# A graph layer block on one core: a shorter list of work before the first gather table, keys and values inside two windows

## The chip, the core and the metric

The kernel runs on one core of a Trainium2 chip. Its engines are PE (matrix products, with PEld for the loading of weights), DVE (vector), ACT (activations), POOL (which issues the gathers) and SP (which issues the plain DMAs). The metric is the device time of one execution in microseconds (us); where several runs are shown, their median.

## The reference

Per node there are 256 features; there are 6250 nodes and 200000 edges, sorted by target node. What is computed, cut to what matters here:

```
xn = layernorm(x)
# gnn, twice: h = LN(t) @ W.T;  t = t + relu(segment_sum(h[row] * dis[row]*ew*dis[col], col) + b)
#   dis = rsqrt(deg), deg = segment_sum(ew, col) with a self loop of weight 1 per node
# mix (linear attention over all nodes):
K, Q = elu(xn @ Wk) + 1, elu(xn @ Wq) + 1;  v = xn @ Wv
KV = einsum('shd,shv->hdv', K, v);  msg = (Q KV) / (Q . sum K)
msg = LN(msg @ Wm);  r = xn + LN(relu(concat(xn, msg) @ W1) @ W2)
x = x + gnn(xn) @ Wp.T + bp + r
x = x + experts(LN(x))            # 8 experts, the 2 best of a gate are kept
```

So the first gnn layer needs, before its first gather, the table of all rows `h * dis`, and with it every node's degree. The mixer needs KV, a sum over all nodes, before its first message.

## The kernel before

Nodes are handled in 49 windows (W) of 128 rows. Layer 1 and layer 2 of the gnn each run over the 49 windows; layer 1 carries the mixer of the same window along, layer 2 the projection and the experts of the window two places back. In a window, edges come in columns of 128. Thirty-one own columns (OWN) and one shared column make 32 messages (8 pieces of 4): POOL gathers 128 rows of the table (`gs`) per column, DVE writes a scatter matrix `ss`, and PE multiplies the two into `acc`. Columns beyond these are rest columns: each goes from DVE (index) to POOL (gather `gr`) to PE in turn. POOL's instructions stand in a fixed order: own columns of window w, the first 8 of window w+1 (16 in layer 2), the rest columns of w.

Every engine runs its own list of instructions in order, and semaphores hold it where it needs another's result. Nothing is scheduled at run time.

The part ahead of layer 1, the prologue, goes like this. DVE finds which columns touch which window, splits the edge weights into three bf16 parts, writes the table of column ranges `tab` (L651 to L699), scales the weights and takes row statistics (L722 to L742). Then comes a loop over the 49 tiles of 128 nodes. ACT writes the normalised rows (L469); SP stores them in `xn_d`; PE transposes them once and multiplies the transpose by Wk, Wv and W6; DVE and ACT make elu(k)+1, v and h; PE adds K times v into two banks. In the same loop the degrees of a tile are counted: DVE writes one-hot matrices of target node and of weight (L757, L759, L767), and PE multiplies 33 columns of them (and the rest columns, L775 to L779) into a bank. Table entries reach an engine's registers by loads from `tab` (L240). After the loop DVE takes the roots of all 196 degree columns, SP spreads them to `dis`, DVE scales 28 and ACT 21 row tiles of h, SP stores them in `h1_d` in blocks of 7, and SP releases POOL with `table1` (L321) when all are stored.

In layer 1 a window's mixer goes query (q), heads (K V by query), merge, hidden, out, between the pieces of messages; its layer norms are chains of small DVE operations (L586 to L604). Layer 2 starts when `table2` (L352) is set.

Of the kernel before, what the change touches and what calls it, by code (L numbers as in the profile page):

```python
# [24 lines left out]
P = 128  # L25
# [11 lines left out]
LO_MIN = 3  # L37
DEG = OWN + 2
# [20 lines left out]
H_ACT = 4 * XG  # L59
RSQRT_BITS = 0x5F3759DF  # L60
NEWTON = 3
LN_LINKS = 5 + 3 * NEWTON
WEIGHT_LOADS = 20
N_CONSTS = 17
# [3 lines left out]
class Chain:  # L68


    def __init__(self, eng, sem, per, turn):
        self.eng, self.sem, self.per, self.turn, self.n = eng, sem, per, turn, 0

    def link(self, ins):

        self.n += 1
        ins.then_inc(self.sem, 1)
        self.eng.wait_ge(self.sem, self.turn * self.per + self.n)


def gps_kernel(nc, x, src_cols, dst_cols, ew_cols, dst_rows, vecs, W6T, W7T, WpT, Wq, Wk, Wv, Wm, W1, W2,
               ln_cols, mix_cols, Wg, bg, eW, eb1, eb2, out):
    with ExitStack() as ctx:
# [15 lines left out]
        xn_d = nc.dram_tensor("xn_d", [(W + 1) * P, D], F32).ap()  # L99
# [63 lines left out]
        xn_keep = sb("xn_keep", [P, D])  # L163
# [15 lines left out]
        acc = bank[0][:, 0:D]  # L179

        def wide(b):
            return bank[b][:, 0:D]
# [6 lines left out]
        drow_i = flat_gs[:, 0:RB * P].bitcast(I32).rearrange("p (b e) -> p b e", b=RB)  # L189
        drow_f = flat_gs[:, RB * P:2 * RB * P].rearrange("p (b e) -> p b e", b=RB)  # L190
        assert 2 * RB * P <= (SLOTS - 1) * D
# [26 lines left out]
        ew_parts = tail.take(NCOL * PARTS, BF16).rearrange("p (c a) -> p c a", a=PARTS)  # L218
# [7 lines left out]
        oh_node = [room.take(DEG * QN, BF16).rearrange("p (c n) -> p c n", n=QN) for _ in range(2)]  # L226
        oh_q = room.take(DEG * Q, BF16).rearrange("p (c q) -> p c q", q=Q)
        oh_w = [room.take(DEG * PARTS * Q, BF16).rearrange("p (c a q) -> p c a q", a=PARTS, q=Q) for _ in range(2)]
# [35 lines left out]
        def _(sp):  # L264
# [3 lines left out]
            sp.dma_start(drow_i, dst_rows).then_inc(s["rows_in"], 16)  # L268
# [21 lines left out]
            for table, b in ((xn_d, W), (h1_d, 0), (h1_d, W + 1), (h2_d, W + 1), (x1_d, W), (r_d, 0)):  # L290
                sp.dma_start(rows(table, b), zero_tile[:, :]).then_inc(s["blank_out"], 16)


            def tile(t, b):
                r0 = sp.snap(t * P) if not isinstance(t, int) else t * P
                sp.wait_ge(s["xn_done"], t + 1)
                sp.dma_start(xn_d[bass.ds(r0, P), :], t_b[b][:, :]).then_inc(s[f"xn_out{b}"], 16)

            tile(0, 0)
            with sp.Fori(0, (W - 1) // 2) as p:  # L300
                tile(2 * p + 1, 1)
                tile(2 * p + 2, 0)

            sp.wait_ge(s["dis_set"], 1)
            for q in range(Q):
                sp.dma_start(dis[q * QN:(q + 1) * QN, 1:W + 1], dis_q[:, q, :]).then_inc(s["dis_in"], 16)

            for n in range(W // XG):
                mine = n % 2 == 0
                g = n // 2 if mine else H_ACT // XG + n // 2  # L310
                sp.wait_ge(s["h_dve" if mine else "h_act"], (n // 2 + 1) * XG)
# [4 lines left out]
            sp.wait_ge(s["blank_out"], 16 * 6)  # L316
            sp.wait_ge(s["kv_acc"], W)
            sp.wait_ge(s["h1_out"], 16 * (W // XG))
            for b in range(2):
                sp.wait_ge(s[f"xn_out{b}"], 16 * ((W + 1 - b) // 2))  # L320
            sp.sem_inc(s["table1"], 1)  # L321
            sp.dma_start(hself[:, :], rows(h1_d, 1)).then_inc(s["self_in"], 16)
            sp.dma_start(u1[:, :], rows(xn_d, 0)).then_inc(s["xn_in"], 16)
            with sp.Fori(0, W) as w:
                here, after, after2 = sp.snap(w * P), sp.snap((w + 1) * P), sp.snap((w + 2) * P)
                piece = sp.snap(w * EW_STEP)
                sp.wait_ge(s["ew_low"], w)
                sp.dma_start(ew_in[:, :], eW[:, bass.ds(piece, EW_STEP)]).then_inc(s["experts_in"], 16)
                sp.wait_ge(s["self_used"], w + 1)
                sp.dma_start(hself[:, :], h1_d[bass.ds(after2, P), :]).then_inc(s["self_in"], 16)  # L330
                sp.wait_ge(s["r_done"], w)
                sp.dma_start(u2[:, :], x[bass.ds(here, P), :]).then_inc(s["x_again"], 16)
                sp.wait_ge(s["xn1_tp"], w + 1)
                sp.wait_ge(s["xn_kept"], w + 1)
                sp.dma_start(u1[:, :], xn_d[bass.ds(after, P), :]).then_inc(s["xn_in"], 16)
                sp.wait_ge(s["h2_done"], w + 1)
                sp.dma_start(h2_d[bass.ds(here, P), :], u4[:, :]).then_inc(s["h2_out"], 16)
                sp.wait_ge(s["x1_done"], w + 1)
                sp.dma_start(x1_d[bass.ds(here, P), :], u5[:, :]).then_inc(s["x1_out"], 16)
                sp.wait_ge(s["r_done"], w + 1)  # L340
                sp.dma_start(r_d[bass.ds(after, P), :], u6[:, :]).then_inc(s["r_out"], 16)
            sp.wait_ge(s["h2_done"], W + 1)
            sp.dma_start(rows(h2_d, W), u4[:, :]).then_inc(s["h2_out"], 16)
# [5 lines left out]
            sp.wait_ge(s["self_in"], 16 * (W + 1))  # L349
            sp.wait_ge(s["xn_in"], 16 * (W + 1))  # L350
            sp.wait_ge(s["xn1_tp"], W + 1)
            sp.sem_inc(s["table2"], 1)  # L352
            sp.dma_start(hself[:, :], rows(h2_d, 1)).then_inc(s["self2_in"], 16)
# [29 lines left out]
        def _(pool):  # L383
# [16 lines left out]
            const(pool.iota(iota_q[:, :], [[1, Q * W]], channel_multiplier=0, allow_small_or_imprecise_dtypes=True))  # L400
            const(pool.memset(win_first[:, W:W + 1], 0.0))
# [22 lines left out]
            def gathers(layer, table):  # L424
# [15 lines left out]
                def rest(n_rest, base):  # L440
                    with pool.Fori(0, n_rest, 1) as i:
                        pool.wait_ge(s["idx_rest_set"], base + i + 1)
                        pool.sem_inc(s["pool_gate"], 1)
# [18 lines left out]
        def _(act):  # L462
            act.wait_ge(s["consts"], N_CONSTS)

            def xn_tile(t, b, p):

                act.wait_ge(s[f"xn_out{b}"], 16 * p)
                act.wait_ge(s["xn_tp"], t)
                act.activation(t_b[b][:, :], xh[:, bass.ds(t, 1), :], ACT.Identity, scale=rstd_all[:, bass.ds(t, 1)],  # L469
                               bias=shift_all[:, bass.ds(t, 1)]).then_inc(s["xn_done"], 1)  # L470

            def turned(t):
                act.wait_ge(s["xn_tp"], t + 1)
                act.wait_ge(s["h_ps"], t)
                act.copy(xT[:, :, :], half(1)).then_inc(s["xT_set"], 1)

            def key_value(t):
                act.wait_ge(s["k_min"], t + 1)
                act.wait_ge(s["k_done"], t)
                act.activation(u3[:, :], u2[:, :], ACT.Exp).then_inc(s["k_exp"], 1)  # L480
                act.wait_ge(s["v_ps"], t + 1)
                act.wait_ge(s["kv_acc"], t)
                act.activation(vx[:, :, 0:P], half(4), ACT.Copy, scale=valid[:, bass.ds(t, 1)])
                act.copy(vx[:, :, P:P + 1], valid[:, bass.ds(t, 1)].unsqueeze(1).to_broadcast([P, KB, 1])
                         ).then_inc(s["v_set"], 1)

            act.wait_ge(s["stats_set"], 1)

            xn_tile(0, 0, 0)
            turned(0)  # L490
            with act.Fori(0, (W - 1) // 2) as p:
                xn_tile(2 * p + 1, 1, p)
                key_value(2 * p)
                turned(2 * p + 1)
                xn_tile(2 * p + 2, 0, p + 1)
                key_value(2 * p + 1)
                turned(2 * p + 2)
            key_value(W - 1)

            act.wait_ge(s["dis_in"], 16 * Q)  # L500
            act.wait_ge(s["h_set"], W)
            with act.Fori(H_ACT, W) as t:
                act.activation(xh[:, bass.ds(t, 1), :], xh[:, bass.ds(t, 1), :], ACT.Copy,
                               scale=dis[:, bass.ds(t + 1, 1)]).then_inc(s["h_act"], 1)
# [12 lines left out]
            with act.Fori(0, W) as w:  # L517
                act.wait_ge(s["xn1_tp"], w + 1)
                act.wait_ge(s["hh_ps"], w)
                act.copy(xT[:, :, :], half(5)).then_inc(s["xn1T_set"], 1)  # L520
                act.wait_ge(s["q_min"], w + 1)
                act.activation(t_a[1][:, :], t_a[0][:, :], ACT.Exp).then_inc(s["q_exp"], 1)  # L522
                act.wait_ge(s["x1_done"], w)
                act.copy(xn_keep[:, :], u1[:, :]).then_inc(s["xn_kept"], 1)
# [3 lines left out]
                next_h(w)  # L528
                act.wait_ge(s["msg_tp"], w + 1)
                act.wait_ge(s["m_ps"], w)  # L530
                act.copy(mT[:, :, :], half(5)).then_inc(s["msgT_set"], 1)
                next_h_scaled(w)
# [75 lines left out]
        def _(dve):  # L608
# [117 lines left out]
            def stat(i):  # L726
                return st_all[:, :, i]
# [647 lines left out]
```

## Time and profile before

| | us |
|---|---|
| median of 3 runs | 4625.01 (4623.41 to 4626.63) |
| the profiled execution | 4632.12 |
| its span, first to last instruction | 4630.4 |
| first gather of layer 1 | 410.5 |
| first gather of layer 2 | 2462.5 |
| PE busy / DVE / ACT / POOL in the span | 3729.9 / 2565.7 / 1222.4 / 3075.8 |
| mean granted clock of PE | 0.903 of 2.4 GHz |

A stretch's bound is read from who waits in it, not from the shares over the whole span: POOL has no gathers before 410.5, and PE's share changes from stretch to stretch. Times in rows count from the first instruction of the execution. In a row of the time line stand the start, the duration, the engine, the line of the kernel, the operation, output and inputs, the count of instructions merged, and in brackets the idle time before it with what ended it; "issue" means that nothing seen in the trace was waited for. Records of matrix products overlap, so a pitch is read from one start to the next. A product of 32-bit operands shows as two records.

### The profile page before, as it was taken

The page shows a single profiled execution, that of the slowest core. Times are in us where ns is not written, and L with a number is a line of the kernel's source. Part 1 is how long each engine was busy: PE and PEld are TensorE (multiplying, and loading weights), DVE is VectorE, ACT ScalarE, POOL GpSimd, SP SyncE. Part 2 cuts the span into 40 slices and gives each one's busy share as a digit, 9 for nine tenths or more (in the row PEclk, how much of TensorE's full clock was granted, in tenths as well). Part 3 has the DMA queues.
Part 4 walks back from the last instruction along what each step waited for, and adds up shares of the span by engine and source line. Part 5 has one row for each costly group of instructions (what it writes and reads, how often), then busy time and mean ns, then how long its engine had stood idle before and what let it go on. Part 6 is the DMA issues. An engine that isn't in the chain of part 4 may idle for free.

```text
span 4630.4 us, 97268 instructions
## 1 busy us (share of the span) xinstructions
PE 3729.9 (81%) x28168; PEld 3130.9 (68%) x28169; DVE 2565.7 (55%) x9071; ACT 1222.4 (26%) x3196; POOL 3075.8 (66%) x3182
## 2 busy tenths in 40 slices
PE   3885677777777767777766999998999999999998
PEld 2773555655556655656555787887888787887877
DVE  6664554554555555555543565665556565665655
ACT  0221001101011110011102344444444444444434
POOL 0003677777777777777775777777777777777772
PEclk8997788888888888888887999999999999999999
DMA  3003344444444444444443333333333333333331
GB/s 133 23 22 114 114 124 125 129 129 126 119 129 128 126 129 124 124 129 125 129 118 96 104 115 113 112 114 112 112 110 116 112 115 107 114 115 111 110 109 44
DMA packets 256504, 516.13 MB, mean 111 GB/s; under 512 B 61752, under 2 KB 154304, under 8 KB 256448
## 3 DMA queue, kind: packets, MB, share of 16 engines
q0 software_dynamic: 151680, 414.39, 31.1%
q1 hardware_dynamic: 104768, 101.19, 6.6%
q14 instruction: 45, 0.37, 0.0%
q8 instruction: 11, 0.18, 0.0%
HBM read 475.60 MB, written 39.71 MB: 111 GB/s over the span
## 4 chain that ended last, share of the span: by engine, by line
PE 42%; DVE 19%; issue 12%; POOL 12%; DMA 8%; DVEq 4%; ACT 2%; POOLq 0%; SPq 0%; ACTq 0%
PE bank L1084 41%; POOL gs L436 12%; DMA gr<-h_d,idx_r 7%; DVE ss L852 4%; DVEq L240 2%; DVE rstd L587 2%; DVE rstd L588 2%; DVE rstd L586 2%; PE bank L1106 1%; DVE st L595 1%; DVEq L852 1%; DVE w L983 1%; ACT L567 1%; DVE u L604 1%; DVE mv L599 1%
## 5 line engine op out<-in xcount | busy, mean ns | idle before, releaser
L436 POOL DMA_INDIRECT gs<-h_d,idx_all x3038 | 2955.4, 973 | 1324.2 <-issue 678.0
L1084 PE MATMUL bank<-gs,ss 128*128 128x256 f32 x6272 | 1601.1, 402 | 11.4 <-DMA gs<-h_d,idx_all 10.3
L1084 PEld LDWEIGHTS bank<-gs,ss 128*128 128x128 f32 x6272 | 1217.4, 202 | 192.0 <-DMA gs<-h_d,idx_all 22.2
L852 DVE TENSOR_SCALAR ss<-iw,dst_f,ew 128x128 f32<-128x128 f32 x3152 | 890.7, 356 | 116.5 <-PE bank L1084 62.6
L1084 PE MATMUL bank<-experts,w 128*128 128x256 f16 x4896 | 628.0, 283 | 23.8 <-DVE w L983 23.7
L1084 PE MATMUL bank<-w,experts 128*128 128x128 f16 x9792 | 615.3, 219 | 1.2 <-DVE w L989 1.2
L1084 PEld LDWEIGHTS bank<-w,experts 128*128 128x128 f16 x9792 | 571.8, 98 | 49.7 <-issue 16.6
L1084 PEld LDWEIGHTS bank<-experts,w 128*128 128x128 f16 x4896 | 481.7, 102 | 107.6 <-DVE w L983 33.1
L1084 PE MATMUL bank<-gr,sr 128*128 128x256 f32 x244 | 124.4, 605 | 501.4 <-DMA gr<-h_d,idx_r 501.4
L1084 PEld LDWEIGHTS bank<-gr,sr 128*128 128x128 f32 x244 | 51.8, 264 | 554.3 <-DMA gr<-h_d,idx_r 554.2
L567 ACT ACTIVATE hT<-bank,eb1c 128x128 f32<-128x128 f32 x816 | 233.4, 369 | 448.9 <-PE bank L1084 438.1
L567 ACT ACTIVATE w<-bank,eb1c 128x128 f32<-128x128 f32 x816 | 233.3, 369 | 240.6 <-PE bank L1084 240.6
L977 DVE SCALAR_TENSOR_TENSOR u<-bank,mask_c,u 128x256 f32<-128x256 f32 x408 | 195.1, 478 | 155.0 <-PE bank L1084 154.1
L522 ACT ACTIVATE t_a<-t_a 128x256 f32<-128x256 f32 x49 | 20.4, 416 | 983.3 <-DVE t_a L900 983.3
L936 DVE SCALAR_TENSOR_TENSOR t_b<-bank,dis,vec 128x256 f32<-128x256 f32 x49 | 23.7, 484 | 445.0 <-PE bank L1084 445.0
L1106 PE MATMUL bank<-ident,u 128*128 128x128 f32 x596 | 121.1, 285 | 153.3 <-DVE u L604 106.1
L983 DVE SCALAR_TENSOR_TENSOR w<-hT,w 128x512 f16<-128x512 f32 x204 | 140.9, 691 | 161.6 <-ACT w L570 158.6
L1106 PEld LDWEIGHTS bank<-ident,u 128*128 128x128 f32 x596 | 75.1, 142 | 208.1 <-DVE u L604 126.0
L444 POOL DMA_INDIRECT gr<-h_d,idx_r x122 | 115.4, 946 | 140.8 <-DVE idx_r L859 111.3
L983 DVE SCALAR_TENSOR_TENSOR w<-w 128x512 f16<-128x512 f32 x204 | 140.2, 687 | 116.9 <-ACT w L570 116.9
L859 DVE COPY idx_r<-src_row 128x1 int32 x122 | 18.8, 154 | 330.1 <-PE bank L1084 291.0
L595 DVE BATCH_NORM_STATS2 st<-bank 128x6 f32<-128x256 f32 x98 | 41.4, 423 | 181.7 <-PE bank L1084 181.7
(249 smaller groups left out, 3948.3 us busy)
## 6 DMA issues: line engine op xcount, KB each, us to landing
gs<-h_d,idx_all POOLq DMA_INDIRECT x3038, 2.8
hself<-h_d SPq DMA_DIRECT2D x100, 128.0 KB
ew_in<-in_eW SPq DMA_DIRECT2D x49, 168.0 KB, 2.3
out<-u SPq DMA_DIRECT2D x51, 128.0 KB
u<-xn_d SPq DMA_DIRECT2D x50, 128.0 KB
h_d<-u SPq DMA_DIRECT2D x50, 128.0 KB
u<-x_d SPq DMA_DIRECT2D x50, 128.0 KB
u<-r_d SPq DMA_DIRECT2D x50, 128.0 KB
```

The costliest lines, as they stand in the source:

```text
L240: return eng.value_load(tab[0:1, row, bass.ds(w, 1)], min_val=low, max_val=high)
L436: pool.indirect_dma_start(gs[:, n, :], None, table[:, :], bass.IndirectOffsetOnAxis(ap=idx_all[:, w, n:n + 1], axis=0)).then_inc(s[f"main_ ...
L444: pool.indirect_dma_start(gr[:, :], None, table[:, :], bass.IndirectOffsetOnAxis(ap=idx_r[:, 0:1], axis=0)).then_inc(s["rest_in"], 16)
L567: act.activation(hT[e % 2][:, j, :], bank[(6, 2)[e % 2]][:, j * P:(j + 1) * P], ACT.Gelu, scale=1.0 / (Z_UP * W_UP), bias=eb1c[:, e, j:j + ...
L586: ch.link(dve.tensor_tensor(t, y, y, ALU.mult))
L587: ch.link(dve.tensor_tensor(t, t, minus_half, ALU.mult))
L588: ch.link(dve.scalar_tensor_tensor(out=y, in0=t, scalar=1.5, in1=y, op0=ALU.add, op1=ALU.mult))
L852: m = dve.tensor_scalar(ss[:, slot + j, :], iw[:, :], dst_f[:, bass.ds(c, 1)], ew[:, bass.ds(c, 1)], ALU.is_equal, ALU.mult)
L977: dve.scalar_tensor_tensor(out=u8[:, :], in0=wide((7, 5)[e % 2]), scalar=mask_c[:, e:e + 1], in1=u8[:, :], op0=ALU.mult, op1=ALU.add).then ...
L983: dve.scalar_tensor_tensor(out=hT_part[e % 2][1][:, :, :], in0=hT[e % 2][:, :, :], scalar=H_UP, in1=hT_part[e % 2][0][:, :, :], op0=ALU.mu ...
L1084: return pe.matmul(out_ap, lhsT, rhs, start=first, stop=last, **kw)
L1106: m = pe.transpose(half(b)[:, k, :], src[:, k * P:(k + 1) * P], ident[:, :])
```

## The change

The prologue keeps only what `h1_d` needs.

- DVE: edge columns first, then the ranges, the row statistics and the scaled weights; the split of the edge weights and the table come after them.
- The double layer norm is folded: ACT makes z = LN(LN(x)) from x (L519 of the new kernel), PE transposes z and multiplies by W6 alone with the bias as a product of one row, ACT copies h (L529). Five pairs of tiles (LEAD) go ahead; then each product tile is followed by the degree count of the tile ten places back, and the last ten counts stand alone.
- The one-hots lie with the column index innermost, so their writes are contiguous, and PE reads them with a step. There are 34 columns in a count now, in two banks.
- Roots are taken in two parts, tiles 0 to 27 and 28 to 48. After the first, ACT scales 28 row tiles and SP stores them while the second part is counted; of the second DVE scales 11, ACT 10.
- `xn_d` is gone: rows are made again from x where they are needed.
- Windows 0 and 1 (KVW) of layer 1 carry keys and values of all 49 tiles, 25 and 24, between their pieces, and no mixer. Their rest columns come after all pieces.
- Window w carries the mixer of window w-2. The mixers of windows 47 and 48 stand alone after the layer; `table2` doesn't wait for them.

```diff
-DEG = OWN + 2
+DEG = OWN + 3
+HALF_W = 4 * XG
+DVE_ROWS = 11
+LEAD = 5
+KVW = 2
+KV_TILES = -(-W // KVW)
...
+            def z_tile(t, b):
+                act.wait_ge(s["z_tp"], t)
+                act.activation(t_b[b][:, :], xh[:, bass.ds(t, 1), :], ACT.Identity, scale=rstd2_all[:, bass.ds(t, 1)],
+                               bias=mean_all[:, bass.ds(t, 1)]).then_inc(s["z_done"], 1)
...
+                for b in range(2):
+                    z_turned(2 * p + (b + 1), 1 - b)
+                    h_row(2 * p + b, b)
+                    z_tile(2 * p + (b + 2), b)
...
+                for i, t in enumerate(tiles):
+                    if t < W - 1:
+                        kv_turned(t + 1)
+                    key_value(t)
+                    if t < W - 2:
+                        kv_rows(t + 2)
...
+            for first, end in ((0, HALF_W), (HALF_W, W)):
+                degrees(first, 0)
+                degrees(first + 1, 1)
+                degrees_read(first, 0)
+                with dve.Fori(first // 2 + 1, end // 2) as p:
+                    for b in range(2):
+                        degrees(2 * p + b, b)
+                        degrees_read(2 * p + (b - 1), 1 - b)
...
+                inv_roots(first, end)
...
+            def rows_h(t, b, following=True):
+                if following:
+                    pe.wait_ge(s["zt_set"], t)
+                    z_flip(t + 1, 1 - b)
+                pe.wait_ge(s["zt_set"], t + 1)
+                pe.wait_ge(s["h_set"], t)
+                by_rows(H_BANK[b], (xT, zT)[b], w6, s["h_ps"], bias=hb[:, 0, :])
...
+            with pe.Fori(1, LEAD) as p:
+                for b in range(2):
+                    rows_h(2 * p + b, b)
+            pe.wait_ge(s["tab_set"], TABLES)
+            with pe.Fori(LEAD, W // 2) as p:
+                for b in range(2):
+                    rows_h(2 * p + b, b)
+                    degrees(2 * p + (b - 2 * LEAD), b)
...
+            def kv_tile(t):
+                if t < W - 1:
+                    kv_flip(t + 1)
+                pe.wait_ge(s["rowT_set"], t + 1)
+                pe.wait_ge(s["elu_done"], t)
+                by_rows(2, (xT, mT)[t % 2], wk, s["proj_ps"])
+                pe.wait_ge(s["v_set"], t)
+                by_rows(3, (xT, mT)[t % 2], wv, s["v_ps"])
+                if t:
+                    kv_sum(t - 1)
...
+            for m in range(W - KVW, W):
+                mix_query(m)
+                mix_heads(m)
+                mix_turn(m)
+                mix_merge(m)
+                mix_turn2(m)
+                mix_hidden(m)
+                if m < W - 1:
+                    mix_flip(m + 1)
+                mix_out(m)
```

On DVE, this is the head of a degree tile in the kernel before (the loads are table entries; `gs` is the room in which the one-hots lie):

```order
L240 TENSOR_LOAD tab
L240 ISA x2
L757 ISA [waits deg_ps]
L757 TENSOR_TENSOR gs<-gs,iota_qb 128x132
L759 ISA
L759 TENSOR_TENSOR gs<-iota_nb,experts 128x1056
L762 ISA
L762 COPY idx_all<-src_row 128x31
```

and this the head of a degree tile in the changed kernel:

```order
L250 TENSOR_LOAD tab
L250 ISA x2
L885 ISA [waits deg_ps]
L885 TENSOR_TENSOR gs<-gs,iota_qb 128x136
L887 ISA
L887 TENSOR_TENSOR gs<-experts 128x1088
L889 ISA
L889 COPY idx_all<-src_row 128x31
```

Behind each of the two follow more loads and the product of weight and one-hot. Before, the load at the head stands once for two tiles and the first of the two has three loads behind; in the change it stands once a tile, with two behind. Keys and products of h no longer follow on DVE.

On ACT, this is one tile of the prologue's loop before (rows for the next tile, exponent of the keys, v and its ones, the transpose):

```order
L469 ACTIVATE t_b<-experts,shift_all,rstd_all 128x256
L480 ACTIVATE u<-u 128x256 [waits k_done,k_min]
L483 ISA [waits kv_acc,v_ps]
L483 ACTIVATE vx<-bank,valid 128x2x128
L484 COPY vx<-valid 128x2
L473 REGISTER_ALU
L475 COPY xT<-bank 128x256 [waits h_ps,xn_tp]
```

and this one tile of keys and values in window 0 of the changed kernel (transpose, exponent, v and its ones, the rows of the tile two places on):

```order
L592 COPY xT<-bank 128x256 [waits v_ps,row_tp]
L597 ACTIVATE t_c<-t_b 128x256 [waits elu_done,low_done]
L600 ACTIVATE vx<-bank,valid 128x2x128 [waits kv_acc,v_ps]
L601 COPY vx<-valid 128x2
L585 ACTIVATE u<-t_a,shift_all,rstd_all 128x256 [waits row_tp,xk_in1]
```

The rows stood ahead of the exponent; now they stand behind the copy of v.

On PE, this is one tile of keys and values in window 0 of the changed kernel; before, the transpose (`t_b`) stood between the product of W6 and the degree counts:

```order
L1303 MATMUL bank<-ident,u 128x128 [waits rowT_set,row_done]
L1303 MATMUL bank<-ident,u 128x128
L1280 MATMUL bank<-wk,mT 128x256 [waits elu_done,rowT_set]
L1280 MATMUL bank<-wk,mT 128x256
L1280 MATMUL bank<-wv,mT 128x256 [waits v_set]
L1280 MATMUL bank<-wv,mT 128x256
L1280 MATMUL bank<-vx,t_c 128x129 [waits v_set,elu_done]
L1280 MATMUL bank<-vx,t_c 128x129
```

The transpose at its head is that of the next tile and waits for that tile's rows (`row_done`); no other work stands between the tiles of one piece.

## Rows read from the trace of the kernel before

**Rows 1.** Two stretches: us, then busy time (count) by engine, clock, DMA.
```profile
78.00:376.00 298.00, 251.16 (x2641) 209.31 (x2641) 181.22 (x540) 84.35 (x242) 0.00 (x0) 0.91 0.06 21
411.00:2444.00 2033.00, 1466.17 (x6757) 1179.80 (x6758) 1026.62 (x4108) 204.12 (x584) 1505.72 (x1580) 0.84 0.43 125
```
**Rows 2.** Time line of POOL: first gathers of both layers, rests of window 1.
```profile
410.49 1.30 POOL L436 DMA_INDIRECT gs<-h_d,idx_all  x1 [381.42 <-SPq L321]
...
510.18 0.94 POOL L444 DMA_INDIRECT gr<-h_d,idx_r  x1 [0.30 <-issue]
515.29 0.94 POOL L444 DMA_INDIRECT gr<-h_d,idx_r  x1 [4.17 <-DVE idx_r L859]
...
2462.48 0.94 POOL L436 DMA_INDIRECT gs<-h_d,idx_all  x1 [17.61 <-SPq L352]
```
**Rows 3.** Time line of DVE: setup, first degree tile, two later heads.
```profile
31.96 0.98 DVE L637 TENSOR_SCALAR src_row<-src_row 128x1568 int32<-128x1568 int32 x1
...
48.34 0.41 DVE L703 TENSOR_TENSOR vec<-vec 128x256 f32<-128x256 f32 x1
...
78.16 0.29 DVE L757 TENSOR_TENSOR gs<-gs,iota_qb 128x132 bf16<-128x132 bf16 x1 [1.05 <-issue]
...
79.85 0.57 DVE L767 TENSOR_TENSOR gs<-gs,experts 128x396 bf16<-128x396 bf16 x1
...
80.76 0.17 DVE L779 TENSOR_TENSOR gs<-gs,experts 128x12 bf16<-128x12 bf16 x1 [0.17 <-DVE gs L776]
...
205.56 0.30 DVE L757 TENSOR_TENSOR gs<-gs,iota_qb 128x132 bf16 x1 [1.14 <-issue]
...
210.69 0.27 DVE L757 TENSOR_TENSOR gs<-gs,iota_qb 128x132 bf16 x1
...
212.54 0.57 DVE L767 TENSOR_TENSOR gs<-gs,experts 128x396 bf16<-128x396 bf16 x1 [0.32 <-issue]
```
**Rows 4.** Time line of PE: a tile at half clock, then one at full.
```profile
103.55 1.91 PE L1084 MATMUL bank<-wv,xT 128*128 128x256 f32 x4
105.25 1.81 PE L1084 MATMUL bank<-w,xT 128*128 128x256 f32 x4
106.90 0.38 PE L1106 MATMUL bank<-ident,t_b 128*128 128x128 f32 x2
107.22 1.01 PE L1084 MATMUL bank<-gs 128*32 128x12 bf16 x34
...
108.83 1.10 PE L1084 MATMUL bank<-wk,xT 128*128 128x256 f32 x4
109.77 1.03 PE L1084 MATMUL bank<-wv,xT 128*128 128x256 f32 x4
110.64 1.03 PE L1084 MATMUL bank<-w,xT 128*128 128x256 f32 x4
```
**Rows 5.** Time line of ACT: copy of v, transpose, next rows.
```profile
88.42 0.46 ACT L483 ACTIVATE vx<-bank,valid 128x256 f32<-128x256 f32 x1
...
88.85 0.37 ACT L475 COPY xT<-bank 128x256 f32<-128x256 f32 x1
89.12 0.61 ACT L469 ACTIVATE t_b<-experts,shift_all,rstd_all 128x256 f32 x1
```
**Rows 6.** Time line of DVE: start of the roots, row scaling, its end.
```profile
375.76 0.24 DVE L822 TENSOR_SCALAR u<-deg_q 32x196 f32<-32x196 f32 x1
...
385.34 0.35 DVE L834 TENSOR_SCALAR experts<-experts,dis  x1 [4.06 <-DMA dis<-dis_q]
...
399.15 0.28 DVE L838 TENSOR_TENSOR kvx<-bank,headmask 128x128 f32<-128x128 f32 x1
```
**Rows 7.** Time line of DVE and PE: a layer norm and what waits.
```profile
492.49 0.43 DVE L595 BATCH_NORM_STATS2 st<-bank 128x6 f32<-128x256 f32 x1 [3.70 <-PE bank L1084]
...
496.28 0.44 PE L1106 MATMUL bank<-ident,u 128*128 128x128 f32 x2 [2.10 <-DVE u L604]
```
**Rows 8.** Time line of PE: first rest product of layer 2.
```profile
2524.85 1.22 PE L1084 MATMUL bank<-gr,sr 128*128 128x256 f32 x2 [19.11 <-DMA gr<-h_d,idx_r]
```

More of the change, by code:

```diff
@@ L289, in _ @@
             sp.wait_ge(s["consts"], N_CONSTS)
-            for table, b in ((xn_d, W), (h1_d, 0), (h1_d, W + 1), (h2_d, W + 1), (x1_d, W), (r_d, 0)):
+            for table, b in ((h1_d, 0), (h1_d, W + 1), (h2_d, W + 1), (x1_d, W), (r_d, 0)):
                 sp.dma_start(rows(table, b), zero_tile[:, :]).then_inc(s["blank_out"], 16)
[L294 to L311, printed above, removed]
+            def tile_x(t):
+                return x[bass.ds(t * P, P), :]
@@ L322, in _, with expert_piece, next_self @@
             sp.dma_start(hself[:, :], rows(h1_d, 1)).then_inc(s["self_in"], 16)
[L323 to L326, printed above, removed]
+            def expert_piece(w, piece):
                 sp.wait_ge(s["ew_low"], w)
                 sp.dma_start(ew_in[:, :], eW[:, bass.ds(piece, EW_STEP)]).then_inc(s["experts_in"], 16)
+            def next_self(w, row):
@@ L477, in key_value @@
[L477 to L485, printed above, removed]
@@ new lines, in z_turned, with h_row @@
+            def z_turned(t, b):
+                act.wait_ge(s["z_tp"], t + 2)
+                act.wait_ge(s["h_ps"], t)
+                act.copy((xT, zT)[b][:, :, :], half(Z_BANK[b])).then_inc(s["zt_set"], 1)
+            def h_row(t, b):
+                act.wait_ge(s["h_ps"], t + 2)
+                act.copy(xh[:, bass.ds(t, 1), :], wide(H_BANK[b])).then_inc(s["h_set"], 1)
+            act.wait_ge(s["stats_set"], 1)
+            z_tile(0, 0)
+            z_tile(1, 1)
+            z_turned(0, 0)
@@ new lines, in _, with h_scaled @@
+            with act.Fori(0, (W - 3) // 2) as p:
+                for b in range(2):
+                    z_turned(2 * p + (b + 1), 1 - b)
+                    h_row(2 * p + b, b)
+                    z_tile(2 * p + (b + 2), b)
+            for t in range(W - 3, W):
+                if t < W - 1:
+                    z_turned(t + 1, (t + 1) % 2)
+                h_row(t, t % 2)
+                if t < W - 2:
+                    z_tile(t + 2, t % 2)
+            def h_scaled(part, first, end):
+                act.wait_ge(s[f"dis_in{part}"], 16 * Q)
+                act.wait_ge(s["h_set"], end + 1)
+                with act.Fori(first, end) as t:
+                    act.activation(xh[:, bass.ds(t, 1), :], xh[:, bass.ds(t, 1), :], ACT.Copy,
+                                   scale=dis[:, bass.ds(t + 1, 1)]).then_inc(s["h_act"], 1)
@@ new lines, in mix_heads, with mix_turn, mix_merge @@
+            def mix_heads(m):
+                pe.wait_ge(s["elu_done"], W + m + 1)
+                pe.wait_ge(s["msg_done"], m)
+                for j in range(KB):
+                    last = mm(half(3, P + HPB)[:, j, :], t_b[0][:, j * P:(j + 1) * P], kvx[:, j, :], True, True)
+                last.then_inc(s["nd_ps"], 1)
+            def mix_turn(m):
+                pe.wait_ge(s["msg_done"], m + 1)
+                flip(5, u8, s["msg_tp"])
+            def mix_merge(m):
+                pe.wait_ge(s["msgT_set"], m + 1)
+                pe.wait_ge(s["r_done"], m)
+                by_rows(4, mT, wm, s["m_ps"])
```

792 lines of the change are left out of this document (472 added, 320 removed).

## Prediction

> **What bounds the kernel now.** I read the busy time by stretch first. In the tile loop (78 to 376 us) PE is busy 251 of 298 us, and POOL does nothing. In the first layer (411 to 2444 us) POOL issues 1580 gathers in 2033 us, one each 1.29 us, while PE is busy 1466 us [rows 1]. So the prologue is a chain of PE, DVE and ACT with POOL idle, and the first layer is POOL's row of gathers: what delays POOL there delays all, and what fits beside it is free. Two marks on POOL's time line measure the change: the first gather at 410.5, and the first rest gather of window 1 at 510.2 [rows 2]. From the second mark on, both kernels have the same gathers left in that layer, so its move is the gain up to the layer's end. A third place is the change of layers: POOL's first gather of layer 2 at 2462.5 [rows 2], and PE's first rest product after it at 2524.9, before which PE was idle for 19.1 us [rows 8]; there POOL bounds, and PE has some slack.
>
> **The start of the products.** Degree tiles start at 78.2 now. The splitting of the edge weights and the tables (L637 to L699, 31.96 to 48.34) take 16.4 us of DVE [rows 3]. The change puts them behind the row statistics, begins with the edge columns instead of waiting for constants, and drops one product with its copy; I give the last two 0 to 6 us, estimated, and take 4. Products begin at 78.2 - 16.4 - 4 = 58, the degree tiles on DVE at about 75.
>
> **The lead of ten product tiles.** PE's order is flip(t+2), then the product of t+1; ACT's is copy, h_row(t), z_tile(t+2). The flip waits for z_tile(t+2), that for h_row(t), that for the product of t. So this is one serial ring: bias and product are six records against the four of 0.87 us (109.77 to 110.64) at full clock and 1.70 us (103.55 to 105.25) at half, so 1.3 or 2.6 us; the flip 0.32 or twice that [rows 4]; ACT's copy 0.27 to the next start and its activation 0.61 [rows 5]; three hand-overs, 0.3. That is 2.8 us at 2.4 GHz and 4.4 at 1.2 GHz. PE idles 40% of it, so I take a mixture, 3.6: 36 us, bounds 28 and 44. With one more product tile the first degrees are counted at 58 + 36 + 4 = 98.
>
> **Degree tiles.** DVE has the same three loads of table entries per tile as before. The reduce and the load ahead of a tile leave DVE idle for 1.14 us before L757, so 1.3 with the reduce at the loop's head, about 1.0 without. From L757 to L767, with two loads between, it is 1.85 (210.69 to 212.54); that the new one-hot operations may be shorter doesn't count, since the loads last longer than the work they lie beside. From L767 to the rest's last operation 0.91 (79.85 to 80.76), and 0.3 for the loop's branch [rows 3]. Sum 1.15 + 1.85 + 0.8 + 0.3 = 4.1 us, bounds 3.9 and 4.4. The 0.8 is 0.91 less some of L767. PE needs per tile 0.32 flip, 1.3 product, 1.0 counts, 0.3 rest, or 2.9 at full clock and 4.5 at half [rows 4], so DVE sets the pace, with PE near it. 48 more tiles take 197 us: 295. The roots and the columns of dis took 375.76 to 385.34, 9.6 us for 196 columns [rows 6]. The first part's 4.5 us of roots stands in DVE's way; its columns and ACT's 28 rows run beside the second part and cost nothing there. The last part: 1.5 for the last count, 8.4 for roots and columns, 11 rows at 0.49 (28 in 13.8 us) 5.4, and the write of the last block, 11.3 from 399.15 to the first gather now [rows 2, 6], 9 with fewer blocks ahead of it. First gather: 295 + 4.5 + 1.5 + 8.4 + 5.4 + 9 = 324, bounds 305 and 350. That is 86 us earlier than now.
>
> The Trainium skill (VectorE: DVE Perf Modes, The perf-mode tier table) has a tensor_tensor of 16-bit operands at two elements a cycle against one for others. L767 would fall from 0.57 us by about 0.2, an estimate by that page, and 49 tiles by some 5 us more than I count; no row of the kernel before shows such an operation at that rate.
>
> **Keys and values in two windows.** Now they share one transpose with the product and lie in the tile loop. In the change each of 49 tiles has a flip, keys, values and the sum on PE. PE alone needs 0.32 + 0.87 + 0.87 + 0.6 = 2.7 us (the 0.6 is what 107.22 to 108.83 leaves beside the counts [rows 4]). But PE's flip of tile t+2 waits for ACT's kv_rows(t+2), which ACT does behind key_value(t), and that waits for the values of t. The ring: values start 0.87 after the keys and end 1.03 later [rows 4]; ACT's copies of v take 0.43 to the next start, the activation 0.61 [rows 5]; hand-overs 0.15; flip 0.32. That is 3.4 us at full clock and 5.4 at half. With PE busy four fifths of it I take 3.6, 176 us. Around it: 64 messages at 0.44, of which a third falls into the ring's gaps, 20 us; 6 us until the first gathers have landed; three rest columns in window 0 that go round DVE, POOL and PE in 5.1 us each, as 510.18 to 515.29 [rows 2], 15 us, no longer beside POOL's work; 9 us at the change of windows, a layer norm of 3.8 (492.49 to 496.28 [rows 7]) and five table loads in front of the next keys; 4 us for the next layer's product. Sum 230 us, bounds 205 and 265, from first gather to the second mark; now it is 99.7. POOL waits: its slots come free at PE's pace. So the second mark is at 324 + 230 = 554, and the change loses 44 us there; of the 310 us that the tile loop frees, two rings that fill no engine take back more than all.
>
> **After the marks.** Windows 2 to 48 keep POOL's gathers and their pace. ACT gains one activation (0.61) and SP loads x where it loaded xn_d: neither is near its end in a window of 40 us, nothing counted. The mixer of two windows is left over at the layer's end. One mixer alone is PE 7.9 us at full clock, 15.8 at half (record counts by [rows 4]), and about 13 elsewhere, two layer norms of 3.8 [rows 7] among it. Two in a row, less what overlaps, keep PE and DVE for 36 to 51 us after the layer's last product; then DVE's tail, the store and the first split take 10 more before experts start. POOL gathers meanwhile, so the 19.1 us of idle PE [rows 8] are saved: from the start to the first rest PE worked 43.3 us by 2462.48 and 2524.85 - 19.11 [rows 2, 8], of which 37 remain. 2462 + 43 + 10 + 37 = 2552 against 2524.9: a loss of 28, bounds 15 and 40. Layer 2 itself is unchanged.
>
> **Sum.** 44 + 28 = 72 us on the profiled execution's 4632.1: 4704. That execution is 7.1 above the median of the runs shown, so 4697 for a median.
>
> **Rivals.** First, faster: the rings may be looser than I read them, loads and ACT's copies hidden behind the queues, so that PE's own time bounds both stages: 2.9 us a degree tile (59 us less) and 2.7 a key tile (44 less, 10 of it given back by messages that find no gap). That gives 4604. It decides where the two new pitches together fall by 1.5 us from 7.7. For it: the gaps before L767 are called issue, and queues may hide part. Against: the same three loads leave DVE idle in the tile loop of now [rows 3], and both rings are waits in program order.
>
> Second, slower still: the one-hots lie the other way round, so a weight column is read at a step of 68 bytes. Now 34 such products take 1.01 us [rows 4], read without steps, so nothing shows the price. If the weight reads double, PE needs 3.8 to 5.5 us a tile and the pace becomes 4.7, 25 us more; at four times 5.6 to 7.3, and 95 more. That gives 4722 to 4792. The Trainium skill (Advanced Engine Details and Errata, SBUF Cachelines) speaks for this: two hits in a 16-byte line are needed for full rate, and such a step has one. No run here shows it yet.
>
> Third, no change: every term at its kind bound (first gather 305, 205 us to the mark, 15 us at the change of layers) still gives 4640; within 0.2%, 9 us, which is about what a measurement of this kernel tells from no change, something of the first rival must be added.
>
> **Chances.** The forecast 0.75, the second rival 0.12, no change 0.04, faster 0.09. Slower by over 0.2% is 0.87. The range leaves out the first rival, and reaches from the kind bounds (4640) to the middle of the second (4765).
>
> **What would show it.** Right: DVE idle before each one-hot with the cause issue and tiles 4.1 us apart; POOL's first gather near 324; in the two key windows PE idle some 0.7 us before each flip with ACT's activation as releaser, tiles 3.4 to 3.8 us apart; the rest gather of window 1 near 554; then a gather each 1.29 us as before; at the change of layers POOL ahead and PE at half clock in two mixers. Wrong: degree tiles near 3 us apart, or PE's count records well over 30 ns apart, or a first gather before 280.

## The result, and the profile after

The changed kernel takes 4805.5 us (median of 8 runs, 4802.9 to 4816.3) against 4630.2 us for the kernel before (median of 8, 4623.4 to 4632.3): a ratio of 1.0384 (95% interval 1.0373 to 1.0396). It is slower, as forecast, but by 175 us and not by 72: above the range of 4640 to 4765.

The time line of POOL after (columns as in [rows 2]) has the marks that answer to [rows 2]: the first gather, the rests of windows 0 and 1, and the first gather of layer 2.

```profile
407.63 1.30 POOL L487 DMA_INDIRECT gs<-h_d,idx_all  x1 [375.33 <-SPq L338]
...
520.12 0.94 POOL L495 DMA_INDIRECT gr<-h_d,idx_r  x1 [63.67 <-DVE idx_r L965]
...
535.45 0.95 POOL L495 DMA_INDIRECT gr<-h_d,idx_r  x1 [4.15 <-DVE idx_r L965]
...
644.41 0.94 POOL L495 DMA_INDIRECT gr<-h_d,idx_r  x1 [69.18 <-DVE idx_r L965]
...
2603.24 0.94 POOL L487 DMA_INDIRECT gs<-h_d,idx_all  x1 [18.64 <-SPq L393]
```

The first rest product of layer 2 on PE, which answers to [rows 8]:

```profile
2695.47 0.59 PE L1280 MATMUL bank<-gr,sr 128*128 128x256 f32 x2
```

From mark to mark, in the two profiled executions (spans 4630.4 and 4804.0 us):

| stretch | before | after | difference | forecast |
|---|---|---|---|---|
| start to first gather | 410.5 | 407.6 | -2.9 | -86.5 |
| to the rest gather of window 1 | 99.7 | 236.8 | +137.1 | +130.3 |
| to the first gather of layer 2 | 1952.3 | 1958.8 | +6.5 | 0 |
| to the first rest product of layer 2 | 62.4 | 92.2 | +29.9 | +28 |
| to the end | 2105.6 | 2108.5 | +3.0 | 0 |
| sum | | | +173.6 | +72 |

One line holds most of the miss: the prologue did not become shorter. Its inside, first by the busy time of the engines (columns as in [rows 1]) in the middle of the degree tiles, after:

```profile
110.00:330.00 220.00, 216.21 (x1645) 148.45 (x1644) 78.65 (x304) 45.63 (x110) 0.00 (x0) 0.50 0.00 0
```

and of the same stretch before:

```profile
110.00:330.00 220.00, 186.31 (x1990) 155.36 (x1988) 135.49 (x405) 63.98 (x184) 0.00 (x0) 0.93 0.06 21
```

PE is now busy 216 of 220 us, at a granted clock of 0.50 (1.2 GHz) against 0.93, and DVE only 79 us. One tile on PE, after (it answers to [rows 4]):

```profile
149.99 0.69 PE L1303 MATMUL bank<-ident,t_b 128*128 128x128 f32 x2
150.61 1.22 PE L1280 MATMUL bank<-hb,ones_row 1*128 1x256 f32 x2
151.76 2.08 PE L1280 MATMUL bank<-w,zT 128*128 128x256 f32 x4
153.76 2.16 PE L1280 MATMUL bank<-gs 128*32 128x12 bf16 x35
155.78 0.19 PE L1280 MATMUL bank<-zero_tile 128*1 128x1 f32 x2
155.90 0.69 PE L1303 MATMUL bank<-ident,t_b 128*128 128x128 f32 x2
```

From flip to flip it is 5.91 us, without a gap: from start to start 0.62 for the flip, 1.15 for the bias, 2.00 for the product, 2.02 for the counts, 0.12 for the rest. Two things are new: the four records of a product take 2.08 us (1.03 at full clock), and 35 counts take 2.16 us where 34 took 1.01. DVE of the same tile (it answers to [rows 3]) waits for PE before it makes the rest's one-hot:

```profile
152.14 0.30 DVE L885 TENSOR_TENSOR gs<-gs,iota_qb 128x136 bf16 x1 [1.04 <-issue]
152.35 0.72 DVE L887 TENSOR_TENSOR gs<-experts 128x1088 bf16<-128x1088 bf16 x1
...
154.08 0.37 DVE L893 TENSOR_TENSOR gs<-gs,experts 128x408 bf16<-128x408 bf16 x1 [0.92 <-issue]
156.08 0.16 DVE L901 TENSOR_TENSOR gs<-gs,iota_qb 128x4 bf16 x1 [1.62 <-PE bank L1280]
```

The last ten tiles have no product, and there DVE does set the pace, as the wait before the counts shows:

```profile
366.89 2.16 PE L1280 MATMUL bank<-gs 128*32 128x12 bf16 x35 [2.10 <-DVE gs L893]
...
370.88 2.16 PE L1280 MATMUL bank<-gs 128*32 128x12 bf16 x35 [1.79 <-DVE gs L893]
...
375.16 2.16 PE L1280 MATMUL bank<-gs 128*32 128x12 bf16 x35 [2.08 <-DVE gs L893]
```

Two tiles take 8.27 us, 4.14 each: the 4.1 of the forecast. In the key windows PE waits once a tile, for ACT's rows, and a tile takes 3.82 us (4.12 where a piece of messages lies between):

```profile
439.18 0.44 PE L1303 MATMUL bank<-ident,u 128*128 128x128 f32 x2 [1.20 <-ACT u L585]
439.46 1.03 PE L1280 MATMUL bank<-wk,mT 128*128 128x256 f32 x4
440.32 1.03 PE L1280 MATMUL bank<-wv,mT 128*128 128x256 f32 x4
441.19 0.61 PE L1280 MATMUL bank<-vx,t_c 128*128 128x129 f32 x4
443.00 0.44 PE L1303 MATMUL bank<-ident,u 128*128 128x128 f32 x2 [1.20 <-ACT u L585]
```

### The profile page after: what moved, and what is told of

Same layout as the page of the kernel before. It is cut to its first block, busy times and chain, and to the rows that moved or that the text cites. A ratio compares the mean times of both kernels' runs of the same rounds, so it can differ in the third digit from the quotient of the medians.

```text
span 4804.0 us, 97975 instructions
## 1 busy us (share of the span) xinstructions
PE 3915.3 (82%) x28413; PEld 3250.6 (68%) x28414; DVE 2530.9 (53%) x9052; ACT 1328.3 (28%) x3409; POOL 3085.2 (64%) x3185
## 4 chain that ended last, share of the span: by engine, by line
PE 48%; DVE 19%; issue 11%; POOL 9%; DMA 7%; ACT 3%; DVEq 3%; SPq 0%; POOLq 0%; ACTq 0%
PE bank L1280 45%; POOL gs L487 9%; DMA gr<-h_d,idx_r 6%; DVE ss L958 4%; PE bank L1303 2%; DVE rstd L717 1%; DVE rstd L716 1%; DVE rstd L718 1%; DVE st L725 1%; DVEq L958 1%; DVEq L250 1%; ACT L697 1%; DVE w L1179 1%; DVE u L734 1%; ACT hT L697 1%
## 5 line engine op out<-in xcount | busy, mean ns | idle before, releaser
L1303 PE MATMUL bank<-ident,u 128*128 128x128 f32 x692 | 141.5, 287 | 243.7 <-DVE u L734 111.6
L1303 PEld LDWEIGHTS bank<-ident,u 128*128 128x128 f32 x692 | 85.9, 142 | 307.7 <-DVE u L734 132.3
```

What stands on the lines that cost most here:

```text
L1303: m = pe.transpose(half(b)[:, k, :], src[:, k * P:(k + 1) * P], ident[:, :])
```

## The experiments

**What held up the prologue: the steps, or the clock?** Four kernels cross the two suspects. In the first, the changed kernel gets back the old layout of the one-hots (of each edit below, only the lines that matter are shown).

```diff
-mm(into, oh_node[b][:, :, c], oh_w[b][:, :, :, c].rearrange("p a q -> p (a q)"), ...)
+mm(into, oh_node[b][:, c, :], oh_w[b][:, c, :, :].rearrange("p a q -> p (a q)"), ...)
```

> The changed kernel with both one-hot operands of the degree counts laid out as before (a weight column is read without steps); nothing else differs. In the changed kernel the 35 counts of a tile take 2.16 us at a granted clock of 0.50, against 1.04 us for 33 at the same clock before, a tile takes 5.9 us and the first gather comes at 407.6. Theory A (the step costs time, and it also keeps the clock at 1.2 GHz): counts about 1.05 us, clock at 0.9 in the tiles, DVE sets a pace of 4.1 to 4.3 us, first gather at 335 to 350. Theory B (the step costs time, the clock is low because keys and values left the tile): counts 1.05 us, clock still 0.5, PE needs 4.9 us a tile, first gather at 365 to 372. Theory C (the step costs nothing): first gather at 405 to 410.

First gather at 373.16, total 4773.1. Its tile on PE:

```profile
204.70 0.69 PE L1303 MATMUL bank<-ident,t_b 128*128 128x128 f32 x2
205.32 1.22 PE L1280 MATMUL bank<-hb,ones_row 1*128 1x256 f32 x2
206.47 2.08 PE L1280 MATMUL bank<-w,zT 128*128 128x256 f32 x4
208.47 1.10 PE L1280 MATMUL bank<-gs 128*32 128x12 bf16 x35
...
209.99 0.68 PE L1303 MATMUL bank<-ident,t_b 128*128 128x128 f32 x2 [0.38 <-issue]
```

The counts are back at 1.10 us, the product is still at 2.08: theory B, with the first gather a little over its 365 to 372. The step cost 34.5 us of first gather, and the granted clock between 110 and 330 us is 0.50 with and without it. Tiles take 4.89 and 5.25 to 5.29 us; the longer ones have a gap of 0.35 to 0.38 us before the flip.

The second adds work to PE; the one-hots keep their steps.

```diff
+for _ in range(2):
+    for k in range(KB):
+        mm(bank[4][:, D:2 * D], (xT, zT)[b][:, k, :], w6[:, k, :], k == 0, k == KB - 1)
 by_rows(H_BANK[b], (xT, zT)[b], w6, s["h_ps"], bias=hb[:, 0, :])
```

> The changed kernel with four further 128x256 products in each tile of the prologue (the same product twice more, into an unused half of a PSUM bank; nobody reads them). Theory A (steps in the one-hots keep the clock low): clock stays at 0.5 beside the counts, a tile takes 5.9 + 2.0 = 7.9 us, first gather near 500. Theory B (the clock is low because too little dense product work is left in a tile): clock rises to about 0.9, the tile needs 3.7 to 4.8 us on PE, first gather at 325 to 360, although PE has more to do.

The clock rose, as theory B has it, but only for part of the time: 0.84 on average between 110 and 330 us. The group of the products in its tile loop, by line (count, busy us, mean ns), where 674 ns is the mean in the changed kernel and 379 that at full clock (in the fourth kernel below):

```profile
L1280 PE MATMUL bank<-w,xT 128*128 128x256 f32 x168 | 51.3, 452 | 0.0
```

The gain did not pay for the added records: tiles of 5.9 to 7.7 us, first gather at 447.6, where theory B had said 325 to 360, total 4848.2. So the clock does depend on the products in a tile, but adding them is no remedy.

The third takes keys and values out of the kernel before, and leaves all else.

```diff
-by_rows(3, xT, wk, s["k_ps"])
+mm(bank[3][0:1, 0:1], zero_tile[:, 0:1], zero_tile[:, 0:1], True, True).then_inc(s["k_ps"], 1)
```

> The kernel before without its keys, values and their sum on TensorE (each replaced by one 1x1 product that only signals, so the attention part of the output is left out); one-hots without steps as before, DVE and ACT do all they did. Theory A (steps keep the clock low): the granted clock between 110 and 350 us stays near 0.91. Theory B (the product mix decides): it falls to about 0.5, as in the changed kernel, with a tile's counts at about 1.0 us and the product of 4 records at 2.0 us; PE then needs some 3.9 us a tile and is not the limit, so the first gather moves little either way (375 to 410).

First its products by line, in the tile loop:

```profile
L1084 PE MATMUL bank<-w,xT 128*128 128x256 f32 x128 | 66.2, 672 | 44.7 <-issue 44.7
```

Then the busy time of its tile loop by engine, as shown above for before and after:

```profile
110.00:330.00 220.00, 146.77 (x1765) 107.85 (x1766) 135.27 (x404) 62.90 (x182) 0.00 (x0) 1.00 0.06 21
```

The mean record of a product takes 672 ns, the time of 1.2 GHz, without any stepped read, and inside a product records start 427 ns apart, as in the changed kernel (216 at full clock). The clock column says 1.00 here, for a reason given at the end; I go by the records. And the first gather stays at 410.34, although PE lost 40 us of work in that stretch: PE did not set the pace of the old tile loop.

The fourth gives the kernel before the stepped layout alone.

> The kernel before with the new layout of the one-hots alone (a weight column read at a step of 66 bytes); order, products, keys and values as before. Theory A (steps cost time and keep the clock low): clock near 0.5 in the tile loop, a tile of 8 to 9 us, first gather at 500 to 560. Theory B (steps cost time, the mix keeps the clock up): clock near 0.9, counts 2.0 us for 33, a tile of 6.4 to 7.1 us, first gather at 425 to 460. Theory C (steps cost nothing, the shorter one-hot operations on DVE help): first gather at 390 to 408.

Clock 0.87 to 0.88, 34 counts in 2.06 us, tiles of 6.70 and 6.94 us in turn, first gather at 448.9, total 4667.4: theory B in each number. Steps cost time at either clock, and with keys and values left in the tile the clock stays up in spite of them.

**Which operand pays for the step?** Only the node one-hots, which are loaded as weights, go back to the old layout.

> The changed kernel with only the node one-hots (the stationary operand of a count, loaded as weights) laid out as before; the weighted one-hots (the moving operand, 12 columns) are still read at a step. With both laid out as before, 35 counts took 1.10 us and the first gather came at 373.2; with both at a step 2.16 us and 407.6. If the weight loads alone pay for the step: counts 1.05 to 1.15 us, first gather at 369 to 375. If the moving reads pay: 2.1 us, first gather at 405 to 410. If both pay a share: in between.

```profile
208.87 1.10 PE L1280 MATMUL bank<-gs 128*32 128x12 bf16 x35
```

First gather at 372.55, total 4770.2: the weight loads pay alone; the moving operand of 12 columns shows no cost at a step. (Here too the clock column reads 1.00 in a run whose records take 674 ns.)

**Would a little more work on PE help without steps?** One further product of four records in each tile.

> The changed kernel with one-hots read without steps (as in the run that gave a first gather at 373.2 with the clock at 0.5 and tiles of 4.9 to 5.3 us) and one further product of four records in each tile of the prologue, into an unused half of a PSUM bank. Theory B (too little dense product work is left in a tile, so TensorE runs at 1.2 GHz): the clock rises, the four-record products take about 1.03 us instead of 2.07, PE needs about 3.7 us a tile, DVE sets a pace of 4.1 to 4.5, first gather at 330 to 350. Rival (the clock needs the old tile with keys and values, or rises only in part): the tile grows by up to 2.0 us to 6.9, first gather at 400 to 470.

Clock 0.50, mean product 664 ns, tiles of 6.60 to 7.09 us, first gather at 457.6, total 4854.6: the rival. One such product did not bring the clock up. The run with two had the steps as well, so the pair differs in layout too; how much is needed, these runs don't tell.

**Is the ring through ACT what made the key windows long?**

```diff
-key_value(t)
 if t < W - 2:
     kv_rows(t + 2)
+key_value(t)
```

> The changed kernel with one edit in ACT's order of the two key windows: the rows of tile t+2 are normed ahead of the keys and values of tile t, not behind them. In the changed kernel a key tile takes 3.82 us, of which PE waits 1.20 us for that ACT activation; the rest gather of window 1 stands 236.8 us behind the first gather. If PE's own ring through that activation is what made these windows long (as forecast): the wait goes, key tiles take 2.8 to 3.2 us, the stretch shrinks to 190 to 210 us, total 4760 to 4780. Rival (another link, keys through DVE and ACT to the sum, closes the ring at once): 3.6 us or more a tile, stretch over 225 us.

PE's wait on ACT is gone, and a smaller one on DVE's keys is there in its place:

```profile
445.80 1.10 PE L1280 MATMUL bank<-wk,xT 128*128 128x256 f32 x4 [0.46 <-DVE t_c L995]
...
448.89 1.10 PE L1280 MATMUL bank<-wk,mT 128*128 128x256 f32 x4 [0.46 <-DVE t_c L995]
```

A tile takes 3.01 to 3.09 us (4.19 where messages lie between). The first gather stands at 407.63 as before the edit, the rest gather of window 1 at 619.77: a stretch of 212.1, 25 us less (2 us short of the gain expected), total 4777.2.

**Do more key windows hide more?**

```diff
-KVW = 2
+KVW = 4
```

> The changed kernel with keys and values spread over four windows instead of two, so four mixers are left over at the end of the layer. Theory: the 49 key tiles last some 190 us wherever they stand, and POOL's gathers of two further windows (about 40 us each) fit beside them: the rest gather of window 3, now 327.4 us behind the first gather, comes at 235 to 260; each further lone mixer costs about 25 us at the change of layers (the second lone one took 26.0 us from product to product), 50 in all; total 4760 to 4785. Rival (PE is full there, messages and key tiles add up): the stretch stays over 300 us, total over 4820.

The rest gather of window 3 comes 280.2 us behind the first gather (688.01 less 407.85) instead of 327.4: 47 us gained, not the 67 to 92 expected, since POOL still waited 15 to 27 us for each of these windows' first rest. From the first gather of layer 2 to its first rest gather it is 138.2 us against 87.0, 25.6 for each further lone mixer, as expected. The two cancel: 4805.7.

**Do the two mendings add up?** The old layout and the earlier rows in one kernel.

> The changed kernel with the two mendings together: one-hots read without steps, and in the key windows the rows of tile t+2 normed ahead of the keys of tile t. Alone they brought the first gather to 373.2 (34 us earlier) and the stretch from there to the rest gather of window 1 to 212.1 (25 us shorter). If the account by marks is right, they add up: first gather at 371 to 376, the mark at 582 to 592, total 4741 to 4751, still some 115 us above the kernel before. Rival (the earlier start or the shorter windows are taken back by POOL, SP or the change of layers): total above 4760.

First gather at 373.27, mark at 585.50, total 4744.5: they add up, and the account by marks holds. It leaves 113 us above the kernel before. Had the first gather come at the forecast 324, 49 us earlier, some 64 would still be left (an estimate from these numbers), so the idea, and not only its slips, loses.

**A better kernel.** Since PE did not set the pace of the old tile loop, I relieved DVE there, first by one operation a tile.

```diff
-dve.tensor_scalar(u2[:, :], wide(3), 0.0, None, ALU.min).then_inc(s["k_min"], 1)
+act.activation(u2[:, :], wide(3), ACT.Relu, scale=-1.0).then_inc(s["k_min"], 1)
```

> The kernel before with one step moved: min(keys, 0) is made on ACT (as a Relu of the negated keys) and no longer on DVE, 0.42 us for each of 49 tiles. Without keys and values on TensorE the kernel before kept its first gather at 410.3, so PE doesn't set the pace of its tile loop. If DVE does: tiles shorten by 0.3 to 0.45 us, first gather at 389 to 396, total 4608 to 4617. Rival (PE and DVE wait for each other in turn, and ACT's longer chain to the keys takes the gain back): first gather at 405 to 415, total within 5 us of the kernel before.

First gather at 395.25, 15 us earlier, but total 4622.3 against 4624.8 beside it in single runs: the layer behind it took 12.7 us more (on this below). Then by both key operations and the index copy (the lines of the copy are left out here):

```diff
+act.activation(u4[:, :], wide(3), ACT.Relu).then_inc(s["k_min"], 1)
+pool.tensor_tensor(u1[:, :], u4[:, :], u3[:, :], ALU.add).then_inc(s["k_done"], 1)
-dve.scalar_tensor_tensor(out=u1[:, :], in0=wide(3), scalar=0.0, in1=u3[:, :], op0=ALU.max, op1=ALU.add)
```

> The kernel before with DVE relieved in its tile loop: ACT makes Relu(-k), Relu(k) and the exponential, POOL (idle there) adds the two parts of the keys and copies the index list; DVE keeps the one-hots, the row scaling and the counts, 1.0 us less of 3.7 busy us a tile. Moving 0.42 us of it brought the first gather from 410.5 to 395.3. If DVE sets the pace: tiles of 4.8 to 5.2 us instead of 6.08, near PE's own 5.1, first gather at 360 to 380, total 4582 to 4612, faster than both kernels. Rival (the keys' longer chain over ACT and POOL to PE, which waits for it at the end of a tile, becomes the ring): first gather at 395 to 420 and no gain.

4590.6 us (median of 5) against 4631.1: a ratio of 0.9916 (95% interval 0.9903 to 0.9930), a small gain but outside the noise, and faster than both kernels. The time line of POOL shows its new addition and the first gather:

```profile
208.48 0.72 POOL L464 TENSOR_TENSOR u<-u 128x256 f32<-128x256 f32 x1 [3.38 <-ACT u L495]
...
366.31 1.30 POOL L436 DMA_INDIRECT gs<-h_d,idx_all  x1 [33.96 <-SPq L321]
```

And the busy time of its tile loop by engine:

```profile
110.00:330.00 220.00, 197.95 (x2329) 170.69 (x2330) 134.27 (x346) 104.88 (x300) 40.35 (x86) 0.99 0.07 25
```

Tiles take 5.1 us on average against 6.0, PE is busy nine tenths at 0.99 of full clock. Of the 44 us gained at the first gather 40 reach the end. Last, the half of the new layout that costs PE nothing, on top of it:

> The kernel before with DVE relieved as in the run at 4590.6 us (keys on ACT and POOL), and of the new layout the half that cost nothing on TensorE: the weighted one-hots, which the counts read as moving operand, lie with the chunks innermost. On DVE that operation took 0.39 us so laid out against 0.58. It lies on DVE's way to the counts, and PE waited 1.05 us for it in every second tile. If DVE still sets the pace: 0.15 to 0.25 us a tile, 7 to 12 us in all, first gather at 354 to 360 against 366.3, total 4576 to 4585. Rival (PE's own 5.0 us a tile or the table loads on DVE bound it now): first gather within 3 us of 366, no difference.

First gather at 361.55 (4.8 us earlier; 6 to 12 were expected), total 4593.1 (0.9919, 0.9906 to 0.9933): no difference from the run before it. In the profiled executions, what was gained ahead of the first gather was lost in the layer, which took 10.7 us more.

## Why the forecast was right in sign and wrong in size

- **Start of the products:** 58 forecast, 59.1 measured.
- **Lead of ten tiles:** it is the ring that I described (PE waits 1.05 us for ACT once a tile), but at 1.2 GHz throughout: 4.89 us a tile and not the mixture of 3.6, for which I had no row. The first counts were done at 114.4 instead of 98. Even the bound of 4.4 was too low, and not for the clock: 1.70 us for four records in [rows 4] is a true price at 1.2 GHz. Three products stand there 1.71, 1.70 and 1.65 us apart (the first is the row below), at a granted clock of 0.50:

```profile
101.00:106.00 5.00, 5.00 (x14) 4.19 (x15) 2.73 (x8) 0.83 (x3) 0.00 (x0) 0.50 0.07 26
101.84 1.91 PE L1084 MATMUL bank<-wk,xT 128*128 128x256 f32 x4
```

  In the new tile, bias and product took 1.15 and 2.00 us where that price gives 0.85 and 1.70. The trace's single records show where: inside the product they start 427 ns apart (425 in the three products above), but in bias and product the first record starts some 590 ns before the second, and the last some 560 before what follows. These 0.6 us a tile lie where PE changes from one kind of work to the next, and my sum had nothing for that. The three hand-overs, for which I gave 0.3 without a row, took 0.12, 0.06 and 0.11.
- **Degree tiles, the step that failed:** "so DVE sets the pace, with PE near it". DVE's pace was right: 4.14 us where nothing else holds it. But I let PE need 2.9 us at full clock or 4.5 at half, and it needed 5.91 and set the pace. First, with keys and values gone the clock was 1.2 GHz for the whole prologue; I had the clock's two prices and never asked which the new tile would get. Second, the stepped weight loads made the counts 2.02 us instead of 1.0; the sign that I had named for this, count records well over 30 ns apart, is there (35 in 2.02 us, 58 ns apart). Third, the 0.6 us of the last point.

  Of the 84 us by which the first gather came later than forecast, the steps made 34.5, as the run without them shows. The other 49 are 13 in the lead and the rest in some 37 tiles at 5.1 us (the run without steps) instead of 4.1. Of these 49 my own prices for 1.2 GHz, 4.4 and 4.5 us, would explain 23; the other 26 are then the changes of work and PE's gaps, an estimate that no run tests. The forecast of 72 us and this 84 make 156.
- **The second rival** was the steps; I gave it 0.12 and priced it with the clock of a mixture. Its 4722 to 4792 come near the result for half of the reason; its upper end was also summed too low (by the middle of 5.6 to 7.3 us, as for the 4.7, it is 113 us more and 4810), and the middle of the ends as they stand is 4757, not 4765.
- **The rule of the cache lines:** the trace agrees with the Trainium skill (Advanced Engine Details and Errata, SBUF Cachelines) for the weights, 2.16 us against 1.10; for the moving operand no penalty showed. The rule of the Trainium skill for 16-bit operands (VectorE: DVE Perf Modes, The perf-mode tier table) agrees as well: L893 took 0.37 us where L767 took 0.57. It bought nothing while PE set the pace.
- **Roots in two parts:** the first part's roots stand in one gap of 9.77 us between counts, 3.9 over the rhythm (4.5 forecast), and from the last count's end at 385.3 to the first gather it is 22.3 us (8.4 + 5.4 + 9 = 22.8 forecast). This part of the change does what it says.
- **Keys and values in two windows:** 230 forecast, 236.8 measured; a tile 3.6 and 3.82. The ring is the one described: taking its link through ACT away shortened the stretch by 25 us. That the sum came so near is in part luck: 49 tiles at 3.82 are 187 us and not 176, and window 0 had four rests and not three (520.12 to 535.45), another 5.1 us, because the change raises LO_MIN, the first own column of window 0, from 3 to 4, which I had not counted; but 16 pieces of messages cost about 0.3 us each (4.12 against 3.82), 5 and not 20 in all.
- **Change of layers:** 28 forecast, 29.9 measured; a further lone mixer costs 25.6.
- **The first rival** (PE's own time as the bound) held for the degree tiles, but the other way round: PE bounds, at twice the time.
- **Not in the sum at all:** 6.5 us in the rest of layer 1 and 3.0 in layer 2 behind its first rest product, where window 0 has the fourth rest again; for neither is the cause shown.

## What to carry to other kernels

Before you move matrix products out of a loop, ask what clock the rest of the loop will run at: price what stays at 1.2 GHz too, and read the price of an operation where it stands between the same neighbours as in the new order. Lay an operand of TensorE out by who loads it: here weights read at a step of 68 bytes doubled a count, the moving side of 12 columns did not mind. And find out which engine sets the pace before you take work from another: taking 40 us of PE's work out of the old loop changed nothing, taking 1 us a tile off DVE made it 0.84% faster.

## What the chip showed that I had not expected

**A busy TensorE at 1.2 GHz.** PE was busy 216 of 220 us and its clock stood at 1.2 GHz from the first product of the prologue to the last count. The Trainium skill (TensorE: Matmul & The Clock Gate, What's actually happening) says that activity releases the clock; by the trace, being busy in the records is not enough (the better kernel's PE was busy 198 of 220 us at 0.99). Without keys, values and their sum a record took 674 ns in the changed kernel, with steps or without, and 672 in the kernel before; one further product did not bring it down (664), two did in part (452), though that pair differs in layout too. Which property of that work counts stays open.

**The clock column can be wrong.** Two runs read 1.00 with the same 2.07 to 2.08 us for four records as runs that read 0.50. Their traces hold no record of the clock before 416.0 and 383.0 us, and the column counts a stretch without a record as full speed. Means over a whole execution suffer too: of the changed kernel's runs five read 0.88 and five 0.92, at the same times (4803.1 to 4806.4 and 4802.9 to 4816.3 us), and 0.04 is what a lost record of its prologue would make. The mean of one well-known product is the safer view.

**Gathers of 1.28 us.** The same 1580 gathers of layer 1 took 2052.0 us in the kernel before and 2064.7, 2060.0 and 2070.7 in the three kernels that started them earlier. In the last, 36 of them take 1.28 us and not 0.95, mostly one in a window; the kernel before has none (its first gather, of 1.30, and theirs aside):

```profile
621.97 1.28 POOL L436 DMA_INDIRECT gs<-h_d,idx_all  x1 [0.30 <-issue]
662.67 1.28 POOL L436 DMA_INDIRECT gs<-h_d,idx_all  x1 [0.30 <-issue]
703.55 1.28 POOL L436 DMA_INDIRECT gs<-h_d,idx_all  x1 [0.30 <-issue]
```

They make up 12 of the 19 us; no experiment looked for their cause.
